# A postnorm block on eight cores: layout of x, the linear attention, the head stacks, the roots, the gating and the orders changed together

**Profiler page.** How to read it: one execution, slowest core, us unless ns; L and a number is a source line. 1 busy time by engine, 2 the same in 40 slices (tenths; PEclk the granted TensorE clock), 3 DMA queues, 4 the chain that set the end, 5 groups by cost and what they waited for, 6 DMA issues and landing times.

```text
span 152.0 us, 2867 instructions; the slowest of 8 cores (148.8 to 152.0 us)
## 1 busy us (share of the span) xinstructions
PE 119.2 (78%) x970; PEld 95.3 (63%) x970; DVE 106.5 (70%) x318; ACT 64.0 (42%) x148; POOL 87.5 (58%) x113
## 2 busy tenths in 40 slices
PE   5519793797359999969999799999999995799000
PEld 1116461474348789857889679887988793869000
DVE  4100798847997899647858856768688578858981
ACT  3005610234501038643676465662878825244011
POOL 7999019355992029562546822538569887636252
PEclk9999999699955799999999999999999999599855
DMA  3894000005123100330005100000000000100102
GB/s 95 180 283 155 6 0 0 4 12 162 39 66 89 49 5 8 99 114 6 2 9 152 57 0 4 4 2 9 0 4 0 0 4 2 34 2 4 34 0 69
DMA packets 5504, 6.72 MB, mean 44 GB/s; under 512 B 369, under 2 KB 4721, under 8 KB 5362
## 3 DMA queue, kind: packets, MB, share of 16 engines
q1 hardware_dynamic: 5490, 6.54, 15.4%
HBM read 2.74 MB, written 0.52 MB: 21 GB/s over the span
## 4 chain that ended last, share of the span: by engine, by line
PE 49%; DVE 21%; DMA 13%; POOL 5%; issue 5%; ACT 2%; SPq 1%; POOLq 1%; DVEq 0%
DMA qk_st<-hl 7%; DVE xh L1267 6%; DMA x_in<-x 6%; PE bank L751 5%; PE bank L609 4%; PE bank L675 4%; PE bank L651 4%; PE bank L658 3%; PE bank L604 3%; DVE x_in L1429 3%; POOL rs L1739 3%; PE bank L601 2%; PE bank L567 2%; PE bank L749 2%; PE bank L613 2%
## 5 line engine op out<-in xcount | busy, mean ns | idle before, releaser
L1328 DVE TENSOR_REDUCE mx<-bank 128x2 f32<-128x512 f32 (+1 forms) x48 | 31.4, 680 | 6.9 <-PE bank L613 4.0
L1021 ACT ACTIVATE shared<-bank 128x512 f32<-128x512 f32 x48 | 27.7, 597 | 17.2 <-PE bank L651 9.3
L1755 POOL TENSOR_SCALAR_AFFINE_SELECT shared<-shared 128x1024 f32<-128x1024 f32 x16 | 17.5, 1092 | 16.3 <-ACT shared L1021 16.2
L1738 POOL TENSOR_SCALAR ve<-mv 128x2 f32<-128x2 f32 x16 | 3.5, 217 | 31.4 <-DVE mv L1256 31.4
L751 PE MATMUL bank<-w_hl,x_hl 128*128 128x256 f32 x96 | 16.9, 295 | 0.0
L609 PE MATMUL bank<-qk_st 126*128 126x256 f32 x64 | 15.9, 343 | 0.0
L751 PEld LDWEIGHTS bank<-w_hl,x_hl 128*128 128x128 f32 x96 | 14.8, 205 | 0.0
L651 PE MATMUL bank<-qk_st 128*128 128x256 f32 x64 | 14.5, 316 | 0.0
L604 PE MATMUL bank<-qk_st 126*128 126x128 f32 x64 | 13.2, 332 | 0.0
L1267 DVE TENSOR_SCALAR xh<-u_lin,mv,rs 128x128 f32<-128x128 f32 x8 | 11.8, 2639 | 1.6 <-POOL rs L1739 1.6
L601 PE MATMUL bank<-above_b,ident_b 128*128 128x512 bf16 x16 | 6.6, 413 | 7.3 <-DMA qk_st<-hl 5.5
(11 more groups left out here) (148 smaller groups left out, 266.4 us busy)
## 6 DMA issues: line engine op xcount, KB each, us to landing
qk_st<-hl SPq DMA_DIRECT2D x12, 256.0 KB
pack<-params SPq DMA_DIRECT2D x1, 1228.0 KB, 12.1
pack<-params SPq DMA_DIRECT2D x1, 770.0 KB, 13.4
x_in<-x SPq DMA_DIRECT2D x2, 256.0 KB, 6.2
out<-u_lin SPq DMA_DIRECT2D x4, 128.0 KB, 1.9
qk_st<-m_hl SPq DMA_DIRECT2D x16, 8.0 KB
pack<-params SPq DMA_DIRECT2D x1, 160.0 KB, 3.0
shared<-expert_b SPq DMA_DIRECT2D x1, 4.0 KB
```

The lines of the kernel that those rows point to most:

```text
L1021: run(dst, src, ACT.Exp, scale=SCALE)._wait_ge(b_ready.sem, b_ready.at(s, slot + 1)).then_inc(b_used.sem, 1)
L1328: vec.tensor_reduce(dst, query_bank(b, slot)[:, :].rearrange("p (g x) -> p g x", g=heads), AX.X, ALU.max)._wait_ge(a_ready.sem, a_ready.at ...
L1755: gp.affine_select(out=blocks, in_=blocks, compare_op=ALU.is_ge, fill=0.0, base=0, pattern=[[0, 2 * G], [1, P]], channel_multiplier=-1)._w ...
```

**Old kernel.**

| | us |
|---|---|
| measured, median of 3 runs (range) | 152.65 (152.52 to 154.35) |
| the profiled execution's own time | 153.6 |
| its span, slowest core (all cores 148.8 to 152.0) | 152.0 |
| PE busy | 119.2 (78%) |
| DVE busy | 106.5 (70%) |
| POOL busy | 87.5 (58%) |
| ACT busy | 64.0 (42%) |

**Task.**

```python
# x: (32, 256, 128) float32
q, k = elu(x @ W_q) + 1, elu(x @ W_k) + 1            # (b, t, 64)
v = x @ W_v
S_t = S_{t-1} + outer(k_t, v_t);  z_t = z_{t-1} + k_t    # causal
o_t = (S_t @ q_t) / max(z_t . q_t, 1e-6)             # S contracted with q over v's index
x = layernorm(x + o @ W_o)
# then one transformer block: 16 heads of 8, rotary inputs
qi = rope(x);  q, k, v = qi @ Wq.T + bq, qi @ Wk.T + bk, x @ Wv.T + bv
attn = softmax(causal(q k^T / sqrt(8)));  ctx = attn @ v
x1 = layernorm(x + ctx @ out_proj.T + b) * ln1_w + ln1_b
g = softmax(x1 @ gate_w.T + gate_b)                  # 8 experts, the best two kept
y2 = layernorm(x1 + sum_top2 g_e * (x1 @ expert_w[e].T + expert_b[e])) * ln2_w + ln2_b
out = layernorm(x + y2)
```

**Change tried.**

- x arrives by token and also by feature (xT0, x_t), so TensorE no longer turns it and ScalarE no longer copies it. The inputs come over two queues, SyncE's and ScalarE's.
- The 1 of elu + 1 is added by a matmul with ones ahead of the projections, so one exponential and one min/max make the feature map. The keys are multiplied with W_o before the masked scores are applied (kw), so the output comes from the masked scores directly.
- The inverse roots are a logarithm and an exponential on ScalarE, in place of an addition and a power on GpSimd.
- A head is a matrix of 64 rows: heads 0 to 7 on partitions 0 to 63, heads 8 to 15 on 64 to 127. Each of the 4 batches has a stack buffer of its own, and each DMA writes 16 rows of 4 K elements. The maxima are one rounded row instead of two.
- The logits are one float32 matmul per tile instead of two; the low part of x1 is made on GpSimd; the gates take a comparison on the integer places, a sum and two products, on VectorE.
- Seven matmuls of warm-up instead of 9, and none of the 16 later ones (first_warm). The lists of all engines are in new orders.

```diff
-ROWS_HI, ROWS_MID, ROWS_LO = 0, 64, 33
-ROW_STEP = 4
-ROW_MAX = 126
+ROW_STEP = 8
...
-    ("ident", P), ("w_lin", 3 * HID),
-    ("causal", TRI), ("halves", 2), ("w_lin_out", 2 * D), ("rope_cos", NT * D), ("rope_sin", NT * D),
-    ("w_qk", 2 * D), ("b_qk", 2), ("w_v", D),
+    ("w_lin", 3 * HID), ("xT0", 2 * T),
+    ("ident", P), ("halves", 2), ("w_lin_out", 2 * D), ("causal", TRI),
...
 class Signal:
...
+        xT_1 = sb("xT_1", [P, 2 * T])
+        xT = [cut["xT0"], xT_1]
...
-        qk_st = ring("qk_st", 3, [P, H, 2, T], F32R)
+        qk_st = ring("qk_st", NB, [P, HH, 2, T], F32R)
...
-        LIN = ((MB, MC), (SB[0], SB[1]))
+        LIN = ((SA[0], MB, SA[1]), (SB[1], SB[0], MC))
...
-                else:
-                    sp.wait_ge(b_ready.sem, b_ready.at(b - 3))
-                rows = [qk_st[i][row:row + ROW_STEP * (HD - 1) + 1:ROW_STEP, :, :, :].rearrange("d h n t -> d (h n t)").bitcast(F32)
+                k = b % 2
+                sp.wait_ge(st_set[b].sem, st_set[b].at(0))
+                rows = [qk_st[b][row:row + ROW_STEP * (2 * HD - 1) + 1:ROW_STEP, :, :, :].rearrange(
+                    "r h n t -> r (h n t)").bitcast(F32)
                         for row in (ROWS_HI, ROWS_MID, ROWS_LO)]
-                sp.dma_start(rows[0], hl[k][:, 0:3:2, :].bitcast(F32))._wait_ge(hi_ready.sem, hi_ready.at(b)).then_inc(stack_landed[b].sem, 16)
-                sp.wait_ge(lo_ready.sem, lo_ready.at(b))
-                for dst, parts in ((rows[1], slice(0, 4, 3)), (rows[2], slice(1, 3))):
-                    sp.dma_start(dst, hl[k][:, parts, :].bitcast(F32)).then_inc(stack_landed[b].sem, 16)
+                sp.dma_start(rows[0], hl[k][:, 0:3:2, :].bitcast(F32))._wait_ge(
+                    hi_ready.sem, hi_ready.at(b)).then_inc(stack_landed[b].sem, 16)
+                sp.dma_start(rows[1], hl[k][:, 0:4:3, :].bitcast(F32))._wait_ge(
+                    lo_ready.sem, lo_ready.at(b)).then_inc(stack_landed[b].sem, 16)
+                sp.dma_start(rows[2], hl[k][:, 1:3, :].bitcast(F32)).then_inc(stack_landed[b].sem, 16)
             def maxima_rows(b, hf):
-                for r in range(2):
-                    first = sp.dma_start(q_st[b % 3][ROW_MAX + r:ROW_MAX + r + 1, hf * HH:(hf + 1) * HH, :].bitcast(F32),
...
+                row = HID * hf + ROW_MAX
+                sp.dma_start(q_st[b][row:row + 1, :, :].bitcast(F32), m_r[hf][:, :].bitcast(F32))._wait_ge(
+                    m_ready.sem, m_ready.at(b, hf + 1)).then_inc(m_landed[hf].sem, 16)
...
-            def first_warm(n):
-                for _ in range(n):
...
+            def ones(j):
+                if j == 0:
+                    pe.wait_ge(one_set.sem, one_set.at(0))
+                for bank_ in LIN[j][0:2]:
+                    mm(bank_[:, 0:T], ones_b[:, 0:P], ones_b[:, 0:T], start=True, stop=False)
+            def lin_projections(j):
                 if j == 0:
                     pe.wait_ge(loaded[0].sem, loaded[0].at(0))
-                for n in range(2 * NT):
-                    last = nc.tensor.transpose(LIN[j][1][:, n * P:(n + 1) * P], x_in[j][:, n, :], ident)
...
+                else:
+                    pe.wait_ge(xt_landed.sem, xt_landed.at(0))
+                for part in range(3):
                     for n in range(2):
-                        last = mm(LB[HID * n:HID * (n + 1), part * T:(part + 1) * T],
+                        last = mm(LIN[j][part][HID * n:HID * (n + 1), 0:T],
                                   w_lin[:, part * HID:(part + 1) * HID], xT[j][:, n * T:(n + 1) * T],
-                                  start=True, stop=True)
-                        if part == 0 and n == 0:
-                            last._wait_ge(xT_ready.sem, xT_ready.at(j))
-                last.then_inc(p2qk_ready.sem, 1)
+                                  start=part == 2, stop=True)
+                    last.then_inc(p2_ready[part].sem, 1)
...
+                for t in range(NT):
+                    last = mm(LIN[j][1][:, t * 2 * D:(t + 1) * 2 * D], kT[j][:, t * P:(t + 1) * P],
+                              cut["w_lin_out"], start=True, stop=True)
                     if t == 0:
                         last._wait_ge(phi_k.sem, phi_k.at(j))
-                last.then_inc(ktok_ready.sem, 1)
-            def lin_values(j):
...
+                last.then_inc(kw_ready.sem, 1)
+            def lin_output(j, n):
+                if n == 0:
+                    pe.wait_ge(kw_copied.sem, kw_copied.at(j))
+                by_tile = kw[j].rearrange("p (t n d) -> p t n d", t=NT, n=2)
+                for t in range(NT):
+                    dst = LIN[j][1 + n][:, t * D:(t + 1) * D]
+                    for s in range(t + 1):
+                        at_ = t * P if s == 0 else T
+                        last = mm(dst, lin_sc[j][n][:, at_:at_ + P], by_tile[:, s, n, :], start=s == 0, stop=s == t)
+                        if t == 0:
+                            last._wait_ge(lin_masked.sem, lin_masked.at(j, n + 1))
+                last.then_inc(p5_ready.sem, 1)
...
                 if n == 0:
                     first = mm(bank_[:, :], ident_b[:, :], above_b[:, :], start=True, stop=False)
                     for g in range(G):
-                        h = G * c + g
-                        last = mm(bank_[:, g * P:(g + 1) * P], q_st[i][0:ROW_MAX, h, 0:P],
...
             def logits(b):
                 for t in range(NT):
-                    for part in range(2):
-                        last = mm(chain_bank(b)[:, t * E:(t + 1) * E],
...
+                    last = mm(chain_bank(b)[:, T + t * E:T + (t + 1) * E], x1T[:, t * P:(t + 1) * P], cut["w_gate"],
+                              start=True, stop=True)
+                    if t == 0:
...
                 last.then_inc(ex_ready.sem, 1)
             warm_up()
-            x_turned(0)
-            x_turned(1)
+            ones(0)
+            ones(1)
             lin_projections(0)
+            lin_keys(0)
+            lin_scores(0)
+            lin_denominators(0)
+            lin_output(0, 0)
             lin_projections(1)
-            lin_scores(0)
-            lin_keys(0)
-            lin_values(0)
-            lin_output(0)
+            lin_output(0, 1)
+            lin_scores(1)
...
-            def feature_parts(j):
-                for n in range(2):
...
+            def loads():
+                act.dma_start(xT_1[:, :], xt_d).then_inc(xt_landed.sem, 16)
+                act.dma_start(x_in[1][:, :, :], x_v[1, :, :, :]).then_inc(x_landed[1].sem, 16)
+                cols = slice(SECTIONS[3], SECTIONS[4])
+                act.dma_start(pack[:, cols], pack_d[:, cols]).then_inc(loaded[3].sem, 16)
+                nc.scalar.preload_act_table_set("natural_log_exp_and_others")
...
+            def inverse_root(mv, ve, rs, mv_ready, ln_ready, rs_ready, b):
+                run(ve[:, :].unsqueeze(2), mv[:, :, 1:2], ACT.Ln, bias=eps_t[:, :])._wait_ge(
+                    mv_ready.sem, mv_ready.at(b)).then_inc(ln_ready.sem, 1)
+                run(rs[:, :], ve[:, :], ACT.Exp, scale=-0.5)._wait_ge(
+                    ln_ready.sem, ln_ready.at(b)).then_inc(rs_ready.sem, 1)
+            def root0(b):
...
+            def maxima_rounded(b, hf):
                 if b > 0:
                     act.wait_ge(m_landed[hf].sem, m_landed[hf].at(b - 1))
-                run(m_hl[hf][:, 0, :], MA[0:HH, 0:T], ACT.Copy)._wait_ge(mT_ready.sem, mT_ready.at(b, hf + 1)).then_inc(mhi_ready.sem, 1)
+                run(m_r[hf][:, :], MA[0:HH, 0:T], ACT.Copy)._wait_ge(
...
+            def x1_copy(b):
+                if b > 0:
+                    act.wait_ge(gl_ready.sem, gl_ready.at(b - 1))
+                    act.wait_ge(x1_lo_ready.sem, x1_lo_ready.at(b - 1))
+                run(x1T[:, :], chain_bank(b)[:, 0:T], ACT.Copy)._wait_ge(
+                    c4_ready.sem, c4_ready.at(b)).then_inc(x1T_ready.sem, 1)
             def x1_high(b):
                 if b >= 2:
                     act.wait_ge(ex_ready.sem, ex_ready.at(b - 2))
-                run(x1_hl[b % 2][:, 0, :], chain_bank(b)[:, 0:T], ACT.Copy)._wait_ge(c4_ready.sem, c4_ready.at(b)).then_inc(x1_hi_ready.sem, 1)
+                run(x1_hl[b % 2][:, 0, :], x1T[:, :], ACT.Copy)._wait_ge(
+                    x1T_ready.sem, x1T_ready.at(b)).then_inc(x1_hi_ready.sem, 1)
...
+            def query_map(j):
+                vec.scalar_tensor_tensor(q_f[j], ex_q[j], 1.0, LIN[j][0][:, 0:T], ALU.min, ALU.max)._wait_ge(
+                    ex_ready_q.sem, ex_ready_q.at(j)).then_inc(phi_q.sem, 1)
...
-            def maxima_low(b, hf):
-                if b > 0:
...
-            def x1_low(b):
-                if b >= 2:
...
-            def places_float(b):
-                vec.tensor_copy(topf[:, :, :], topi[:, :, :])._wait_ge(topi_ready.sem, topi_ready.at(b)).then_inc(topf_ready.sem, 1)
...
-                                             topf[:, :, r:r + 1].to_broadcast([P, NT, E]), ALU.is_equal)
-                    if r == 0:
```

(253 more changed lines are left out.)

567 lines of the change are left out of this document (269 added, 298 removed).

**Outcome.** New time over old: 1.190, so slower.

The changed kernel takes 183.34 us (median of 4 runs, 182.2 to 196.81) against 153.29 us before (median of 4): the ratio is 1.190, with a 95% interval of 1.175 to 1.205. It is slower by 19%. In some executions the cores of one die are slower at a lower clock, whatever the kernel, and the ratio leaves these out. In the profiled execution the eight cores, which do the same work, span 159.8 to 181.3 us.

What follows compares the result with a forecast made beforehand. The prediction took TensorE to bound the kernel from about 60 to 120 us, with savings ahead and behind: 152.65 - 6 - 5.5 - 3.5 + 0.5 = 138 us, range 132.5 to 144.

Steps and rivals of the forecast that it cites:

- The step that failed: TensorE's full stretch, about 60 to 120 us: only a few matmuls go, so its length should nearly stay.
- The term for the clock: TensorE at the units' start: without the 16 warm-up matmuls it may sit at a low clock; 0.5 us added.
- The path to a slower kernel that was named: Roots queue on ScalarE; low clock and gaps stretch TensorE's 76 us by 10%, early gain lost: about 156 us; slower 0.03.
- The start: Ahead of the full stretch: fewer steps bring the first residual from 20.84 us to near 14.5 us, 6 us less.
- The stall of VectorE: Third batch's normalisation, 7.02 us beside GpSimd's memsets: later place and half-size fills take off about 5.5 us.
- The end: Last 30 us: four serial roots halved on ScalarE, logits not behind the low part, gates off GpSimd; 3.5 us less.
- The sum without the clock: Whole kernel: savings of 6 us at the start, 5.5 us at the stall and 3.5 us at the end.

**Why the prediction was wrong.**

The main cause is the number of rows that the head matmuls use. The changed kernel took 183.34 us against 153.29 before, where 138 were forecast. The change turned each head from a matrix of 126 or 128 rows into one of 64, and TensorE then ran at half its clock for tens of microseconds while it was busy without a pause. With the heads alone put back the changed kernel took 149.82 us instead of 183.34. With the head matmuls of the kernel before reading 64 rows of their stack, and nothing else touched (which leaves out a part of each sum), it took 209.03 us instead of 153.34.

- **The step that failed: "The change takes only a few matmuls out of that stretch, so its length should nearly stay".** The stretch is the one from about 60 to 120 us. The step counted matmuls at the clock of the trace before, 1.00, and did not ask what keeps that clock up. (Nor was the stretch full throughout: PE was busy 8.65 us from 60 to 70 us and 9.17 us from 80 to 90 us.) At a given clock the price was indeed the same: four 64-row matmuls of 128 columns took 0.66 us at clock 1.00, four 128-row ones 0.64 us before. But the clock did not stay. In the changed kernel four 10-us stretches from 40 to 80 us show PE 10.00 us busy at 0.50. On its slowest core the lower clock between 40 and 130 us cost an estimated 35.6 us by (1 - clock) x length; with the heads back the same sum is 3.5 us (0.82 and 0.83 in two stretches). The difference, 32 us, is nearly all of the 33.5 us that the heads give back.
- **The term for the clock was 0.5 us, with the missing warm matmuls as its reason.** The reason was the wrong one. Taking the 16 warm matmuls out of the kernel before cost some 1.5 us (154.87 against 153.34, a ratio of 1.003 to 1.023). Twelve dense ones put ahead of the first unit of the changed kernel left it at 185.9 us: on one core the units then started at 1.00 and the clock fell to 0.51 after 6 us of unbroken PE work, on another they ran at 1.00 until after 80 us. The path to a slower kernel that was named, about 156 us, had the low clock in it, but tied to gaps in TensorE's full stretch. There were none: PE was busy 90.0 of the 90 us from 40 to 130 us.
- **The start, 6 us forecast.** The first residual was to begin near 14.5 us instead of 20.84; it began at 21.3 (20.0 to 22.0 us over the eight cores). The condition set for it, that the larger first load lands no later than x did, held: the projections ran at 7.62 us, where x had landed at 10.7. What was left out is a second load. The keys' product now stands ahead of the scores and needs W_o, which that load brings: PE waited 5.1 us for it and started at 14.32 us. On this core the granted clock was also 0.50 from 10 to 20 us; on the core where it stayed at 1.00 the residual began at 20.0 us, so the clock is little of the miss.
- **The stall of VectorE, 5.5 us forecast.** The mechanism was right: two normalisation operations had taken 7.02 us, from 36.92 us on, beside two of GpSimd's memsets, and after the change each takes 0.34 us. The memsets before:

```profile
36.83 6.96 POOL L1717 MEMSET qk_st<- 128x4096 f32 x2
```

  The Trainium skill, "SBUF — State Buffer", section "SBUF: two separate sides", calls the port pair of these two engines "an exclusive lock, not a bandwidth split"; the trace agrees, with 7.02 us for two operations that take 0.34 us each when GpSimd does not hold it.
- **The end, 3.5 us forecast.** A root on ScalarE takes 0.290 + 0.205 us instead of 0.217 + 0.718 on GpSimd, so half of it was saved, as forecast; four in series are 1.8 us. The term as a whole was about right too. With the heads put back, the time from the end of the last matmul to the end of the span is 7.8 us on the slowest core, 11.0 before; over all cores it is 7.7 to 9.2 us, 10.4 to 11.0 before.
- **The sum without the clock.** The forecast took 15 us off for all of this. With the heads put back, and so with no part of the row effect, 3.5 us came (149.82 against 153.34). On the slowest cores PE starts its units at 37.2 us instead of 40.6 and ends its last matmul at 140.2 us instead of 141.0. So the units started 3.4 us earlier, where 11.5 us had been forecast for start and stall together, the end gained 3.2 us as said, and the middle, in which the rest of the stall's share should have come, lost 2.6 us instead. PE has new gaps there: 7.88 us busy in the stretch from 60 to 70 us, 8.75 us from 110 to 120 us, where the kernel before had 8.65 and 10.00. From 50 us on PE waits 3.3 us for stack DMAs, 2.2 before, and 2.0 us in one wait for VectorE, 0.9 before. An earlier start and a removed stall were added up as if nothing else limited the chain of stacks. Which of the new orders opens those gaps is open; no run took them apart.

What stays open as well: which quantity the chip looks at. The runs show that the time rises as the rows in use fall (126 rows in the matmuls that form the scores for the maxima 154.5 us, 96 rows 158.8, 64 rows 168 to 182, 64 rows in the second forming of the scores too 209). With 96 rows only rows of constants went, whose products are zero, so it is not the useful work that counts. The runs do not tell rows apart from anything that goes with them, such as power, nor do they show why the fall comes on some cores and not on others.

**What to carry to other kernels.**

Before a matmul is made narrower in its contraction, to save rows, memory or fills, ask what else keeps TensorE's clock up: 64-row matmuls cost the same at the same clock and can halve it. Rows of constants that look like waste may be what keeps it up. Read the granted clock beside PE's busy time, stretch by stretch and on all cores; "PE 100% busy" at 0.50 is a stall that no wait shows. And undo one part of a large change at a time: here all the other parts together were worth 2.4% (1.5 to 3.3%), and one hid them behind 19%.

**What the runs showed of the hardware.**

- The granted clock can fall and stay at 0.50 with PE busy 10.00 us of 10. The Trainium skill, "TensorE: Matmul & The Clock Gate", section "What's actually happening", says that the clock follows "how busy the PE has been recently". Busy in the profile's sense is not all that counts here: the changed kernel's stretches from 40 to 80 us are fully busy and stay low, while the kernel before has 8.65 us of 10 busy at 1.00.
- The fall is not the same on all cores nor in all executions of one program: the changed kernel's cores span 159.8 to 181.3 us with mean clocks from 0.876 to 0.722, on identical work. The time of the slowest core gets the worst draw of eight. All eight are at 0.50 from 40 to 60 us; on the two fastest the clock is 1.00 from 70 us on, though the 64-row matmuls go on.
- A memset on GpSimd does not hold every VectorE operation. In the changed kernel four residuals, which read a PSUM bank, ran from 33.45 us in the middle of the memsets (31.5 to 38.5 us) and took 0.34 to 0.35 us each; before, two normalisations, which read SBUF, had taken 7.02 us together beside two memsets. The operations differ in more than where they read, so which property decides was not isolated.
- A stack DMA of 256 KB that writes 16 rows landed 4.52 us after its issue in the changed kernel's chain; with 8 rows, after the heads were put back, 5.61 us at the same place in the order. The two rows differ in the other traffic too, so this was not isolated.
